# Loading the feed-forward weights, and preparing its first two groups, inside the last attention tiles

### What does this kernel compute?

```python
def reference(x, attention weights, w_gate, w_up, w_down):       # x: (16, 2048, 1024)
    x = x + rwkv6(layernorm(x))         # see below
    x = x + ffn(layernorm(x))
    return x

def rwkv6(x):
    # token shift: xr, xk, xv, xw are mixes of x and of x one step earlier
    r = sigmoid(xr @ W_r.T); k = xk @ W_k.T; v = xv @ W_v.T
    w = -softplus(-(xw @ W_w.T)) - 0.0001
    def step(s, rkvw):                  # 16 heads of 64, state 64 x 64
        bonus = exp(u + k_t)[..., :, None] * v_t[..., None, :]
        o_t = einsum('bhi,bhij->bhj', r_t, s + bonus)
        s = exp(w_t)[..., None] * s + k_t[..., :, None] * v_t[..., None, :]
        return s, o_t
    o = scan(step)
    o = (o - mean(o)) * rsqrt(var(o) + EPS) * ln_w + ln_b
    return (o * r) @ W_o.T

def ffn(x):                             # 1024 -> 4096 -> 1024
    # bitlinear: weights cut to -1, 0, 1 by the mean of their absolute values,
    # activations rounded to 8 bits by the maximum of their row
    return bitlinear(silu(bitlinear(x, w_gate)) * bitlinear(x, w_up), w_down)
```

### What was edited?

Three things are changed. W_o is allocated further back among the attention's buffers, so that the gate and up weights of the feed-forward stage lie over W_w, W_r, W_k and W_v alone; the down weights lie over xT, dx, the mixes, lp and a part of e1, and the x1 buffers over e1 to xin. SyncE loads gate and up in tile 14 (the last but one), each once the projections that read those weights are done, and ahead of that tile's store of x1; in tile 15 it loads x1 of three groups, then the down weights once all pieces are put, and issues the first two transposes. ScalarE and VectorE normalize and round groups 0 and 1 between the chunks of tile 15's part A, and VectorE rounds group 1 in part B, ahead of the last four sums of the output projection. The functions themselves (`ln2`, `h_apply`, `stats2`, `nbias2`, `h_quant`, `tr_h`, `tr_g`) are moved up and not altered. TensorE's program is the same.

```diff
-            W = {k: A("W" + k, [128, 8, 1024], BF16) for k in "wrkvo"}
+            W = {k: A("W" + k, [128, 8, 1024], BF16) for k in "wrkv"}
...
             q8 = [A("q8_%d" % i, [128, 1024], F8) for i in range(2)]
+            W["o"] = A("Wo", [128, 8, 1024], BF16)
...
+            def load_gate_up():
+                for i in range(2):
+                    sy.wait_ge(q_q8[i], 16 * 32)
+                sy.wait_ge(p_w, 4 * NT)
+                sy.wait_ge(p_r, 4 * NT)
+                sy.dma_start(out=wg[:], in_=wide(g8_h)).then_inc(q_w8[0], 16)
+                sy.wait_ge(p_k, 4 * NT)
+                sy.wait_ge(p_v, 4 * NT)
+                sy.dma_start(out=wu[:], in_=wide(u8_h)).then_inc(q_w8[1], 16)
+
+            def load_down():
+                sy.wait_ge(v_ak, 4 * NT)
+                sy.wait_ge(p_args, 8 * NT)
+                for g in range(3):
+                    sy.dma_start(out=x1[g][:], in_=rows(x1_h, g)).then_inc(q_x1[g], 16)
+                for i in range(2):
+                    sy.wait_ge(q_q8[i], 16 * (NCHUNK // 2))
+                sy.dma_start(out=wd[:], in_=wide(d8_h)).then_inc(q_w8[2], 16)
...
                 if n + 1 < NT:
                     turn_kt(n + 1)
+                if n == NT - 2:
+                    load_gate_up()
+                if n == NT - 1:
+                    load_down()
+                    tr_h(0)
+                    tr_h(1)
                 store_x1(n)
 
             for i in range(2):
                 sy.wait_ge(q_x1st[i], 16 * NT)
-                sy.wait_ge(q_q8[i], 16 * (NCHUNK // 2))
-            sy.wait_ge(v_on, 4 * NT)
-            sy.wait_ge(p_o, 4 * NT)
-            for g in range(3):
-                sy.dma_start(out=x1[g][:], in_=rows(x1_h, g)).then_inc(q_x1[g], 16)
-            for w, h, q in ((wg, g8_h, q_w8[0]), (wu, u8_h, q_w8[1]), (wd, d8_h, q_w8[2])):
-                sy.dma_start(out=w[:], in_=wide(h)).then_inc(q, 16)
...
-            tr_h(0)
-            tr_h(1)
             tr_g(0)
...
ScalarE, part_a:
                     if c < 3:
                         sum_chunk(n)
+                    if n == NT - 1:
+                        (ln2, h_apply)[c % 2](c // 2)
                 rs(n, 3)
...
-            for g in range(2):
-                ln2(g)
-                h_apply(g)
...
VectorE, part_a:
                     q_chunk(n)
+                    if n == NT - 1:
+                        if c == 2:
+                            h_quant(0)
+                        if c % 2 == 0:
+                            stats2(c // 2)
+                        else:
+                            nbias2(c // 2)
...
VectorE, part_b:
                     norm1(n, 3)
                     norm2(n, 3)
+                if n == NT - 1:
+                    h_quant(1)
...
-            for g in range(2):
-                stats2(g)
-                nbias2(g)
-                h_quant(g)
```

More of the change, by code:

```diff
@@ L232, in store_x1, with tr_h, tr_g @@
                     sy.dma_start(out=rows(x1_h, 2 * n + g), in_=xr[g][:]).then_inc(q_x1st[g], 16)
+            def load_gate_up():
[15 more added lines that the diff above has]
+                sy.dma_start(out=wd[:], in_=wide(d8_h)).then_inc(q_w8[2], 16)
+            def tr_h(g):
+                sy.wait_ge(v_hqb, g + 1)
+                if g >= 2:
+                    sy.wait_ge(p_up, 8 * (g - 1))
+                sy.dma_start_transpose(out=hqT[g % 2][:], in_=hqb[:]).then_inc(q_hT, 16)
+            def tr_g(g):
+                sy.wait_ge(v_gqb, g + 1)
+                if g >= 1:
+                    sy.wait_ge(p_dn, g)
+                sy.dma_start_transpose(out=gqT[:], in_=gqb[:]).then_inc(q_gT, 16)
             load_x(0)
@@ L456, in unit, with ln2, h_apply @@
                         r_fin(m, 0)
+            def ln2(g):
+                sc.wait_ge(v_st2, g + 1)
+                sc.activation(rs2[:, 0:1], mv2[:, 1:2], AF.Ln, bias=eps_c)
+                sc.drain()
+                sc.activation(rs2[:, 1:2], rs2[:, 0:1], AF.Exp, scale=-0.5).then_inc(s_ln2, 1)
+            def h_apply(g):
+                sc.wait_ge(v_nb2, g + 1)
+                sc.activation(hh[:], x1[g % 4][:], AF.Identity, bias=nb2[:, 0:1],
+                              scale=rs2[:, 1:2]).then_inc(s_h, 1)
             def part_a(n):
@@ L496, in _ @@
                 part_b(n)
[L499 to L508, removed]
             def silu(g, fc):
@@ L731, in o_add, with stats2, nbias2, h_quant @@
                 v.tensor_add(xr[g][:, cols], xr[g][:, cols], bank(u % 2)).then_inc(v_x1, 1)
+            def stats2(g):
+                v.wait_ge(q_x1[g % 4], 16 * (g // 4 + 1))
+                v.bn_stats(bst2[:, 0:6], x1[g % 4][:, 0:512])
+                v.bn_stats(bst2[:, 6:12], x1[g % 4][:, 512:1024])
+                v.drain()
+                v.bn_aggr(mv2[:], bst2[:]).then_inc(v_st2, 1)
+            def nbias2(g):
+                v.wait_ge(s_ln2, g + 1)
+                v.scalar_tensor_tensor(nb2[:, 0:1], mv2[:, 0:1], -1.0, rs2[:, 1:2], ALU.mult,
+                                       ALU.mult).then_inc(v_nb2, 1)
+            def h_quant(g):
+                i = g % 2
+                v.wait_ge(s_h, g + 1)
+                v.reduce_max(hmx[:, 0:1], hh[:], axis=AX.X, apply_absolute_value=True)
+                v.drain()
+                v.tensor_scalar_max(hmx[:, 1:2], hmx[:, 0:1], 1e-5)
+                v.drain()
+                v.reciprocal(hmx[:, 2:3], hmx[:, 1:2])
+                v.tensor_mul(dqg[:, i:i + 1], hmx[:, 1:2], wsc[:, 6:7])
+                v.tensor_mul(dqu[:, i:i + 1], hmx[:, 1:2], wsc[:, 7:8])
+                v.drain()
+                v.tensor_scalar(hmx[:, 3:4], hmx[:, 2:3], 127.0, None, ALU.mult)
+                v.drain()
+                v.tensor_scalar(hq[:], hh[:], hmx[:, 3:4], RND, ALU.mult, ALU.add)
+                if g >= 1:
+                    v.wait_ge(q_hT, 16 * g)
+                v.drain()
+                v.tensor_scalar(hqb[:], hq[:], -RND, None, ALU.add).then_inc(v_hqb, 1)
             def part_a(n):
@@ L815, in _ @@
                 part_b(n)
[L818 to L847, removed]
             def prod(g, fc):
```

### Where does the old version spend its time?

How to read it: one execution, slowest core, us unless ns; L and a number is a source line. 1 busy time by engine, 2 the same in 40 slices (tenths; PEclk the granted TensorE clock), 3 DMA queues, 4 the chain that set the end, 5 groups by cost and what they waited for, 6 DMA issues and landing times.

```text
span 2606.0 us, 43064 instructions; the slowest of 8 cores (2582.0 to 2606.0 us)
## 1 busy us (share of the span) xinstructions
PE 2235.1 (86%) x15746; PEld 1174.5 (45%) x15746; DVE 1578.8 (61%) x2645; ACT 856.8 (33%) x1438; POOL 449.2 (17%) x400
## 2 busy tenths in 40 slices
PE   2588888888777767783699999999999999999998
PEld 1355555555544444452344444444444444444443
DVE  4577777777888878864354554545455454545542
ACT  2255555554444333341122121222212122221210
POOL 1011111105666667661000000000000000000000
PEclk9788999999989888995899999999999999999998
DMA  9866555554556665444412223121212312121231
GB/s 179 155 179 179 178 179 178 171 167 98 162 163 171 164 171 164 151 134 170 121 41 69 45 65 69 45 69 41 69 45 66 67 48 69 41 69 43 67 65 33
DMA packets 300766, 284.05 MB, mean 109 GB/s; under 512 B 240912, under 2 KB 245264, under 8 KB 300560
## 3 DMA queue, kind: packets, MB, share of 16 engines
q1 hardware_dynamic: 262992, 155.46, 23.7%
q0 software_dynamic: 37568, 125.85, 17.5%
HBM read 184.79 MB, written 46.14 MB: 89 GB/s over the span
## 4 chain that ended last, share of the span: by engine, by line
PE 69%; DVE 8%; DMA 7%; issue 6%; ACT 3%; POOL 2%; DVEq 2%; SPq 1%; ACTq 1%; POOLq 0%
PE ps L1173 32%; PE ps L1184 17%; PE ps L925 5%; PE ps L943 4%; PE ps L1030 2%; DVE mix L627 2%; PE ps L1012 2%; POOL neg L316 2%; PE ps L1092 1%; DVE vb L673 1%; DVE q L558 1%; PE ps L1095 1%; PE ps L1064 1%; DMA hqT<-hqb 1%; PE ps L1085 1%
## 5 line engine op out<-in xcount | busy, mean ns | idle before, releaser
L1173 PE MATMUL ps<-wg_s,hqT 128*128 128x512 fp8e4 x2048 | 485.5, 380 | 48.5 <-DMA hqT<-hqb 47.4
L1173 PE MATMUL ps<-wu_s,hqT 128*128 128x512 fp8e4 x2048 | 485.0, 380 | 0.0
L515 ACT ACTIVATE sil<-ps,dqg 128x512 f32<-128x512 f32 x256 | 174.8, 687 | 895.0 <-PE ps L1173 894.3
L1184 PE MATMUL ps<-wd_s,gqT 128*128 128x512 fp8e4 x2048 | 453.5, 383 | 7.1 <-DMA gqT<-gqb 7.1
L854 DVE SCALAR_TENSOR_TENSOR gu<-ps,dqu,sil 128x512 f32<-128x512 f32 x256 | 192.0, 750 | 315.1 <-PE ps L1173 238.7
L1173 PEld LDWEIGHTS ps<-wg_s,hqT 128*128 128x128 bf16 x2048 | 200.2, 98 | 292.6 <-issue 53.3
L316 POOL TENSOR_SCALAR neg<-stg,wsc 128x1024 bf16<-128x1024 f32 x96 | 286.5, 2984 | 230.1 <-DVE q L558 185.8
L1184 PEld LDWEIGHTS ps<-wd_s,gqT 128*128 128x128 bf16 x2048 | 201.7, 99 | 253.8 <-issue 23.7
L1173 PEld LDWEIGHTS ps<-wu_s,hqT 128*128 128x128 bf16 x2048 | 200.8, 98 | 242.8 <-issue 2.1
L627 DVE SCALAR_TENSOR_TENSOR mix<-dx,cf_s,xT 128x256 bf16<-128x256 bf16 x512 | 238.2, 518 | 2.5 <-issue 0.2
L881 DVE SCALAR_TENSOR_TENSOR x<-ps,dqd,x 128x1024 f32<-128x1024 f32 x32 | 41.1, 1284 | 252.8 <-PE ps L1184 252.8
(11 more groups left out here) (109 smaller groups left out, 2757.8 us busy)
## 6 DMA issues: line engine op xcount, KB each, us to landing
stg<-wgt POOLq DMA_DIRECT2D x64, 512.0 KB, 5.7
stg<-wut POOLq DMA_DIRECT2D x64, 512.0 KB, 5.4
stg<-wdt POOLq DMA_DIRECT2D x64, 512.0 KB, 4.6
xin<-x SPq DMA_DIRECT2D x32, 512.0 KB, 6.3
xres<-x SPq DMA_DIRECT2D x32, 512.0 KB, 6.1
x<-xres SPq DMA_DIRECT2D x32, 512.0 KB, 3.3
x<-x SPq DMA_DIRECT2D x32, 512.0 KB, 4.1
out<-x SPq DMA_DIRECT2D x32, 512.0 KB, 3.2
```

The lines of the kernel that those rows point to most:

```text
L515: sc.activation(sil[fc % 2][:], bank(fc % 2), AF.Silu, scale=dqg[:, g % 2:g % 2 + 1]).then_inc(s_sil, 1)
L1173: i = t.matmul(bank(b), hqT[g % 2][:, kc, :], w[:, kc, fc * 512:(fc + 1) * 512], start=(kc == 0), stop=(kc == 7))
L1184: i = t.matmul(bank(4 + hf), gqT[:, kc, :], wd[:, kc, hf * 512:(hf + 1) * 512], start=(kc == 0), stop=(kc == 31))
```

### How fast was the old version?

| | us |
|---|---|
| three runs: lowest / median / highest | 2614.12 / 2758.98 / 2782.36 |
| the profiled execution's own time | 2607.55 |
| its span (slowest core, core 3) | 2606.0 |
| spans of the other cores | 2582.0 to 2602.0 |

### What happened to the run time?

Run time went down by 1.0%.

| | before | after |
|---|---|---|
| median of four runs, us | 2686.55 (2612.51 to 2782.36) | 2584.44 (2582.53 to 2590.63) |
| ratio | | 0.9896, 95% interval 0.9874 to 0.9918 |
| spans of the eight cores in the profiled execution, us | 2582.0 to 2606.0 | 2564.4 to 2581.8 |

In some executions the cores of one half of the chip, or of both, run at a lower granted clock (0.88 beside 0.94 in one run) and the time is some per cent longer; the ratios here leave such runs out, of before 2782.36 and 2758.98. What the change brings is 1.04% of 2612.51, 27 us (21 to 33), and not the distance of the two medians.

A forecast was written before the change was run, and what follows sets the result against it. Between the stages it took the DMA queues to bound the kernel (94% busy in a 46.6 us gap); 46.6 - 8 - 10, about 28 us off 2614.12, gave 2586 us, range 2566 to 2608.

The forecast's parts named there:

- The sum: Whole kernel: 46.6 us for the gap less 8 for rounding and 10 for traffic, about 28 us off.
- The base: The time that the 28 us were taken off: 2614.12 us, the lowest run, giving 2586 us.
- The gap: Between attention's last sum (1210.5 us) and first gate matmul (1257.1): early weights, x1 and two groups save at most 46.6 us.
- The traffic: Gate and up loads (8.4 MB, 27 us) from near 1154 us: about 16 us free, 10 us given back.
- The rounding: VectorE preparing groups 0 and 1 in tile 15, 3.4 us to round a group: 8 us given back, an estimate.
- The rest of the program: The 32 groups behind the first gate matmul: the same work at the same addresses, so no change.
- The prediction's way to a slower kernel: 8.4 MB delay pieces and x1 store 27 us, VectorE another 10, rounding 8 to 12: about 2618 us; no separate chance.

### Why was the prediction right in its time, and which of its steps failed?

The change made the kernel 27 us faster (ratio 0.9896, 0.9874 to 0.9918). **The main cause is the early loading of the weights: it takes the wait for 12.6 MB out of the gap between the stages, and 11 us of that are given back, since 8.4 MB of it now run beside the last weight pieces of tile 14.** With the weights loaded early and the groups prepared behind the attention, as before, the kernel took 0.9891 of the time before, the whole gain: the gap fell from 49.5 to 11.2 us (means over eight cores), and tile 15 began 12.7 us later. With the groups prepared early and the weights loaded behind, it took 0.9985 (0.9965 to 1.0005), no gain clear of noise.

The sum. The prediction took 46.6 us for the gap, gave 8 and 10 back for the rounding and for the traffic, and came to 28; 27 was measured, so the time of 2586 us held (2584.44). Part of that is luck. In the means over eight cores the two costs came to 24.7 us (13.5 up to tile 15, the last tile of the attention, and 11.2 in it) and not to 18; the gap, by 1.7 us, and the feed-forward stage, by 2.4, made up 4.1 of the 6.7 that were missing.

The base. The 28 us were taken off 2614.12, the lowest of the three runs. The median of those runs was 2758.98: as a change from that median, 2586 us forecasts 173 us, 6.3%, which no term of the sum holds, and six times what was measured. The sum names 2614.12, and off that base its size is 1.1%, beside the 1.04% that was measured; but the forecast itself stands as a time alone, without that size.

The gap. The prediction read it as 46.6 us, from one core's chain of waits, and took all of it off. Over eight cores it was 49.5 and is 1.2. That step held.

The traffic: this step failed. The prediction started the loads of the gate and up weights (8.4 MB, 27 us by its reckoning) 28 us ahead of tile 15, took the DMA engines as 43% busy there, and so had 16 us of the 28 free and 10 us left to hold up the pieces and x1. The 43% are the mean of 75 us (1107 to 1182). In the 28 us themselves, on the same core before the change, they were 64% busy (PE, PEld, DVE, ACT, POOL busy; clock; DMA share; GB/s), and over the eight cores, in the last 28 us ahead of tile 15, 57 to 66%:

```profile
1154.00:1182.00 28.00, 12.75 (x92) 5.88 (x92) 15.41 (x18) 1.79 (x3) 23.20 (x17) 0.80 0.64 208
```

By the prediction's own working that leaves 10 us free and 17 to be held up. What came lies between: the two loads took 36 to 40 us on the eight cores, from the issue of gate to the landing of up, and not 27, and tile 15 began 41 us behind that issue, and not 28. Meanwhile the put of a finished weight piece (its transfer to DRAM) took 6.5 to 7.6 us (medians of each core) instead of 2.1 to 4.0, and VectorE, which needs a buffer back from such a put, waited 24.8 to 28.3 us for puts instead of 7.8 to 12.3. Tile 15 begins 1008.1 to 1009.1 us behind tile 1 in the three kernels that load 8.4 MB in tile 14, and 995.6 to 999.0 in the four that don't, 11.2 us between the means. With gate and up cut to 1 MB a put took 3.2 us and the kernel 0.9851 of the time before; with all bytes loaded one tile later it took 2.1 and 0.9830. With x1 loaded ahead of gate, tile 15 took 1.6 us less. So the term that was set at 10 is 11 for the pieces and about 2 for x1.

The Trainium skill, DMA: Bandwidth & Descriptors, in Queues, rings and completion order, says that each DMA engine takes turns between the queues that have work, and takes the descriptors of one queue in order. The traces agree: the puts on GpSimd's queue became slower but went on (2.1 to 6.5 us) beside the weights on SyncE's, while the store of x1, in the same queue as the weights and behind them, took 17.9 us instead of 3.3.

The rounding. The prediction counted 8 us for VectorE's work in tile 15. With gate and up cut to 1 MB, or loaded behind the attention, that tile took 36.9 and 37.1 us; without the preparation, in the kernel before and in the one with the weights alone loaded early, 28.0 and 27.8: 9 us. The size was nearly right. What the prediction missed is the other side of this term: it had the preparation as one of the things that close the gap, and did not ask what that part closes by itself. It is 10 us (gate 11.2 us behind the last sum without it, 1.2 with it), so it brings what it costs.

The rest of the program. The prediction took the 32 groups as unchanged; they take 2.4 us less. The first matmuls, which no longer come out of a long wait, were 2.9 us shorter on the cores shown below, which would cover it.

The prediction's way to a slower kernel, in which the pieces are held up for the full 27 us of the transfer, did not come: the pieces went on beside it, and tile 15 came 11 us later.

### What carries over to other kernels?

A load moved out of a gap is paid for where it lands: look in the trace at which small transfers share the DMA engines there and who waits for them, and put the load where none does (here one tile later: 0.983 instead of 0.990 of the time before). How free the DMA engines are is read from the very stretch in which the load will run, not from a longer one around it (64% busy here, and not 43%). Work moved ahead of a stage on the chain, such as the preparation of the groups, is worth the gap that it closes less the chain that it lengthens (10 and 9 us here); where they are equal, the move is worth nothing. A forecast in microseconds names the time that it is taken off and gives its size in per cent beside it.

### What did the runs show of the hardware?

TensorE's pause between the stages costs more than its own length. The first matmuls of the feed-forward stage, before (behind 47.42 us of idle time) and after (timeline of PE: start, us, instruction, idle before it):

```profile
1257.13 3.57 PE L1173 MATMUL ps<-wg_s,hqT 128*128 128x512 fp8e4 x8 [47.42 <-DMA hqT<-hqb]
1260.50 3.06 PE L1173 MATMUL ps<-wu_s,hqT 128*128 128x512 fp8e4 x8
1263.39 1.89 PE L1173 MATMUL ps<-wg_s,hqT 128*128 128x512 fp8e4 x8
```

```profile
1237.08 1.89 PE L1193 MATMUL ps<-wg_s,hqT 128*128 128x512 fp8e4 x8 [1.26 <-DVE xres L746]
1238.80 1.89 PE L1193 MATMUL ps<-wu_s,hqT 128*128 128x512 fp8e4 x8
```

Before, TensorE did nothing between 1215 and 1255 us and its granted clock there was 0.50, the lower of its two levels (1.2 GHz); between 1257 and 1263 us it was still 0.51, and the first two sets of eight matmuls took 3.57 and 3.06 us where later ones, at 1.00, take 1.89: 2.9 us in all. After, the output projection runs up to the gate, the granted clock from 1237 us on is 1.00, and the sets take 1.89 us from the first on. The mean time from the first gate matmul to the end agrees: 1346.6 us behind a gap of 49.5, 1347.5 behind 31.7, 1346.0 behind 11.2, and 1343.5 to 1345.0 where the gap is 1.2. The Trainium skill, TensorE: Matmul & The Clock Gate, in Part 1: The HAM clock gate, has the same two levels and an idle array at the lower one. This trace agrees: 0.50 behind the idle stretch, 1.00 in the matmuls that follow.

The put of 128 KB is a second surprise: with 4 MB loads in flight on another queue it took 6.5 to 7.6 us instead of 2.1 to 4.0, and with two buffers for the finished pieces that was enough to hold tile 15 back by 11 us.
